# Expert rows weighted by VectorE out of PSUM and added to a table of token sums by scatters with addition

### What is the reference?

```python
scores = softmax(z @ gate_w.T)                  # z = layernorm(h), N = 3072 rows
topk_w, topk_idx = top_k(scores, 2)
topk_w = topk_w / (topk_w.sum(-1, keepdims=True) + 1e-20)
keep = position of the choice within its expert < capacity
comb[n, topk_idx] += topk_w * keep
g, u = z @ we_gate[e].T, z @ we_up[e].T
eo = (silu(g) * u) @ we_down[e].T
y = einsum('neh,ne->nh', eo, comb)
sh = (silu(z @ ws_gate.T) * (z @ ws_up.T)) @ ws_down.T
out = h + y + sh
```

### What does the change do?

The table of places `expert_out` (two rows per token) becomes `token_sums` (one row per token, plus spare rows for empty slots). A staged row now also carries the two weights of its token. SyncE begins the table by storing H (with the shared expert's rows added) batch by batch. All 8 shared batches run ahead of the experts. A unit's rows are read out of PSUM by VectorE, which multiplies them by their weights (`share`) in one instruction, in place of ScalarE's copy; GpSimd scatters them with addition into the sums. The scatters of an expert wait until all those of the expert before have landed, and the marks of the next expert are worked out between the two halves of an expert. The gathers, `combine` and the stores of H are gone; eight copies from DRAM to DRAM make the output. The `expert_out` table is no longer zeroed at the start.

```diff
-SH_FIRST = 7
+SH_FIRST = B
...
-ROWS = TOPK * TOK
+ROWS = 1 + TOK + CAP
...
-            for rows in (xs, eo):
+            for rows in (xs,):
...
-            G.iota(rt["home_i"][:], pattern=[[2 * TB * P, B], [2, TB]], base=-OUT_OF_RANGE, channel_multiplier=2 * TB).then_inc(homes_made, 1)
+            G.iota(rt["home_i"][:], pattern=[[SEQ, B], [P, TB]], base=1, channel_multiplier=1).then_inc(homes_made, 1)
...
-            act.wait_ge(counted, 1)
+            act.wait_ge(weighed, TOPK)
...
         link(V.reciprocal(col(den), col(den)))
+        for k in range(TOPK):
+            V.tensor_tensor(col(wgt[k]), col(top[k]), col(den), ALU.mult).then_inc(weighed, 1)
...
-        link(V.tensor_tensor(w, col(top[k]), col(den), ALU.mult))
-        link(V.tensor_tensor(w, w, kp, ALU.mult))
...
-    for c, x in ((D, rt["home"]), (D + 1, rt["who"][0])):
+    for c, x in ((D, rt["home"]), (D + 1, rt["who"][0]), (D + 2, rt["wgt"][0]), (D + 3, rt["wgt"][1])):
...
                     sp.wait_ge(turned, 2 * e - 2)
                     sp.wait_ge(out_found, e - 1)
+                    sp.wait_ge(parts_found, 2 * e - 2)
                 sp.dma_start(xin[q][:], xs_rows[e]).then_inc(xin_loaded[q], 16)
+
+            def begin_sums(b):
+                sp.wait_ge(rows_read, job_s(b) + 1)
+                sp.dma_start(sum_rows[b], H[:, b * TB:(b + 1) * TB, :]).then_inc(begun, 16)
 
             sp.wait_ge(sh_lo, 2)
             load_weights(1, 1, False)
+            for b in range(IN_DRAIN + 1):
+                begin_sums(b)
             for q in range(4):
                 sp.wait_ge(scat[q], 16 * TB * TOPK * (B // 4))
             load_tokens(0, 0, False)
             load_tokens(1, 1, False)
+            for b in range(IN_DRAIN + 1, B):
+                begin_sums(b)
             for e in range(2, NE):
                 load_weights(e, e % 2, True)
                 load_tokens(e, e % 2, True)
             for q in range(2):
                 sp.wait_ge(y_stored[q], 16 * XT * (UNITS // 2))
             for b in range(B):
-                sp.dma_start(rows_of[b].rearrange("p t k d -> p (t k d)"), eo_rows[b]).then_inc(gath[b], 16)
-            for b in range(B):
-                sp.wait_ge(comb, TB * TOPK * (b + 1))
-                sp.dma_start(out[b].rearrange("(t p) d -> p t d", p=P), H[:, b * TB:(b + 1) * TB, :]).then_inc(stored, 16)
+                sp.dma_start(out[b], sums[1 + b * SEQ:1 + (b + 1) * SEQ, :]).then_inc(stored, 16)
...
+            G.iota(spare_i[:], pattern=[[XP, 2 * XT]], base=1 + TOK, channel_multiplier=1).then_inc(spare_made, 1)
+            pool.wait_ge(spare_made, 1)
+            G.tensor_copy(spare[:], spare_i[:]).then_inc(spare_made, 1)
+            pool.wait_ge(spare_made, 2)
+
+            def find(e):
+
+                q = e % 2
+                marks = lambda c: xin[q][:, :, c]
+                pool.wait_ge(xin_loaded[q], 16 * (e // 2 + 1))
+                G.tensor_scalar(empty[:, q, :], marks(D), 0.0, None, ALU.is_equal).then_inc(empty_found, 1)
+                G.tensor_scalar(is_first[:, q, :], marks(D + 1), float(NE - e), None, ALU.is_equal).then_inc(order_found, 1)
+                pool.wait_ge(empty_found, e + 1)
+                G.tensor_tensor(aside[:, q, :], empty[:, q, :], spare[:], ALU.mult).then_inc(aside_found, 1)
+                pool.wait_ge(order_found, e + 1)
+                G.tensor_scalar(is_second[:, q, :], is_first[:, q, :], -1.0, 1.0, ALU.mult, ALU.add).then_inc(other_found, 1)
+                G.tensor_tensor(share0[:, q, :], is_first[:, q, :], marks(D + 2), ALU.mult).then_inc(parts_found, 1)
+                pool.wait_ge(aside_found, e + 1)
+                G.tensor_tensor(row[:, q, :], aside[:, q, :], marks(D), ALU.add).then_inc(row_found, 1)
+                pool.wait_ge(other_found, e + 1)
+                G.tensor_tensor(share1[:, q, :], is_second[:, q, :], marks(D + 3), ALU.mult).then_inc(parts_found, 1)
+                pool.wait_ge(row_found, e + 1)
+                if e >= 2:
+
+                    for h in range(2):
+                        pool.wait_ge(y_stored[h], 16 * XT * (e - 1))
+                G.tensor_copy(out_row[:, q, :], row[:, q, :]).then_inc(out_found, 1)
+                pool.wait_ge(parts_found, 2 * e + 2)
+                G.tensor_tensor(share[:, q, :], share0[:, q, :], share1[:, q, :], ALU.add).then_inc(share_found, 1)
+
+            def add_rows(e, h):
+
+                u = 2 * e + h
+                pool.wait_ge(rows_read, job_e(0, u) + 1)
+                for t in range(XT):
+                    G.indirect_dma_start(
+                        out=sums[:, :], out_offset=bass.IndirectOffsetOnAxis(ap=out_row[:, e % 2, h * XT + t:h * XT + t + 1], axis=0),
+                        in_=y_out[h][:, t, :], in_offset=None, bounds_check=ROWS - 1, oob_is_err=True, compute_op=ALU.add).then_inc(y_stored[h], 16)
+
+            find(0)
+            pool.wait_ge(begun, 16 * B)
             for e in range(NE):
-                marks = lambda c: xin[e % 2][:, :, c]
-                pool.wait_ge(xin_loaded[e % 2], 16 * (e // 2 + 1))
-                G.tensor_scalar(first[:, e, :], marks(D + 1), float(NE - e), float(OUT_OF_RANGE), ALU.is_equal, ALU.add).then_inc(first_found, 1)
-                pool.wait_ge(first_found, e + 1)
-                G.tensor_tensor(row[:, e, :], first[:, e, :], marks(D), ALU.add).then_inc(row_found, 1)
-                pool.wait_ge(row_found, e + 1)
-                G.tensor_copy(out_row[:, e, :], row[:, e, :]).then_inc(out_found, 1)
                 pool.wait_ge(out_found, e + 1)
-                for h in range(2):
-                    u = 2 * e + h
-                    pool.wait_ge(rows_read, job_e(0, u) + 1)
-                    for t in range(XT):
-                        G.indirect_dma_start(
-                            out=eo[:, :], out_offset=bass.IndirectOffsetOnAxis(ap=out_row[:, e, h * XT + t:h * XT + t + 1], axis=0),
-                            in_=y_out[h][:, t, :], in_offset=None, bounds_check=ROWS - 1, oob_is_err=False).then_inc(y_stored[h], 16)
+                if e:
+
+                    for h in range(2):
+                        pool.wait_ge(y_stored[h], 16 * XT * e)
+                add_rows(e, 0)
+                if e + 1 < NE:
+                    find(e + 1)
+                add_rows(e, 1)
...
-            def combine(b):
-                dve.wait_ge(gath[b], 16)
-                dve.wait_ge(rows_read, job_s(b) + 1)
-                for k in range(TOPK):
-                    if k:
-                        dve.wait_ge(comb, TB * (TOPK * b + k))
-                    for t in range(TB):
-                        i = b * TB + t
-                        V.scalar_tensor_tensor(out=H[:, i, :], in0=rows_of[b][:, t, 1 - k, :], scalar=wgt[k][:, i:i + 1],
-                                               in1=H[:, i, :], op0=ALU.mult, op1=ALU.add).then_inc(comb, 1)
-
+            def y_of(i, r):
+
+                dve.wait_ge(rows_ready, job_e(i, r) + 1)
+
+                dve.wait_ge(y_stored[r % 2], (i * 2 + r // 2) * (16 * XT))
+                dve.wait_ge(share_found, expert(i, r) + 1)
+                c = r % 2 * XT
+                V.tensor_tensor(y_out[r % 2][:], rowsO[0:XP, 0:XT * D].rearrange("p (t d) -> p t d", t=XT),
+                                share[:, xin_of(r), c:c + XT].unsqueeze(2).to_broadcast([XP, XT, D]), ALU.mult).then_inc(rows_read, 1)
...
                 units(dve, step)
-                last_batches()
+                y_of(0, UNITS - 2)
+                y_of(0, UNITS - 1)
 
             def step(i, r):
                 if exists(i, r + 1):
                     x_low_e(i, r + 1)
-                else:
-                    x_low_s(SH_FIRST)
+                if exists(i, r - 2):
+                    y_of(i, r - 2)
...
-            def y_of(i, r):
-
-                act.wait_ge(rows_ready, job_e(i, r) + 1)
-
-                act.wait_ge(y_stored[r % 2], (i * 2 + r // 2) * (16 * XT))
-                A.activation(y_out[r % 2][:].rearrange("p t d -> p (t d)"), rowsO[0:XP, 0:XT * D], ACT.Copy).then_inc(rows_read, 1)
...
-                for b in range(SH_FIRST, B):
-                    for j in range(SB):
-                        hidden_s(b, j)
-                    if b > SH_FIRST:
-                        down_s(b - 1)
-                down_s(B - 1)
```

More of the change, by code:

```diff
@@ L62, with ssm_phase @@
 assert XT * XP == HALF and 2 * HALF == CAP
-def ssm_phase(nc, io, scratch, per, xs, eo):
+def ssm_phase(nc, io, scratch, per, xs):
     with ExitStack() as ctx:
@@ L496, in attention @@
         masks_made, route_step, r_exp, prefix = sem("masks_made"), sem("route_first"), sem("r_exp_first"), sem("prefix_first")
-        counted = per["counted"]
+        counted, weighed = per["counted"], sem("weighed_first")
         routed, z_rows = per["routed"], per["z_rows"]
@@ L543, in gpsimd @@
             for x in ring:
-                G.memset(x[:, :, :, D + 2:XW], 0.0).then_inc(homes_made, 1)
```

(53 more changed lines are left out.)

### What does the profiler show before the change?

One profiled execution on the slowest core, in us unless ns is written; L12 is line 12 of the kernel. 1 busy time (PEld: TensorE's weight loads), 2 busy tenths in 40 slices (PEclk: granted clock), 3 DMA queues, 4 the chain that ended last, 5 costly groups with the idle time before them and its releaser, 6 DMA issues.

```text
span 625.2 us, 11862 instructions
## 1 busy us (share of the span) xinstructions
PE 484.3 (77%) x4596; PEld 459.7 (74%) x4596; DVE 431.2 (69%) x1106; ACT 299.2 (48%) x537; POOL 143.7 (23%) x169
## 2 busy tenths in 40 slices
PE   0024451557999999999998899999999999999930
PEld 0023440457899999999998899999998888889930
DVE  4999872566789879788688656554755655556367
ACT  1611212544787786786893745543343344343300
POOL 1000001100000000000001764361045655546600
PEclk9999999857999999999996889999999999999985
DMA  5997315315021030220001321128426544651188
GB/s 132 415 419 265 90 37 168 48 14 169 9 26 18 10 25 10 18 26 2 0 2 61 107 99 55 55 82 164 110 91 170 114 117 114 162 121 52 48 329 277
DMA packets 39194, 66.13 MB, mean 106 GB/s; under 512 B 13940, under 2 KB 30968, under 8 KB 38888
## 3 DMA queue, kind: packets, MB, share of 16 engines
q1 hardware_dynamic: 29496, 49.29, 25.4%
q0 software_dynamic: 8576, 16.01, 11.3%
q10 hardware_dynamic: 1072, 0.15, 0.1%
HBM read 32.69 MB, written 34.44 MB: 107 GB/s over the span
## 4 chain that ended last, share of the span: by engine, by line
PE 46%; DMA 10%; DVE 9%; issue 7%; POOL 6%; ACT 4%; POOLq 0%; SPq 0%; DVEq 0%; ACTq 0%
DMA xin<-expert_rows 7%; PE blocks L934 7%; PE blocks L936 6%; PE blocks L935 6%; POOL expert_out L1396 5%; PE blocks L1675 4%; PE blocks L1676 3%; PE blocks L1677 3%; DVE H L1471 2%; PE turn L923 2%; PE rows L1700 2%; PE rows L1702 2%; PE rows L1701 2%; PE rows L929 2%; PE turn L1728 2%
## 5 line engine op out<-in xcount | busy, mean ns | idle before, releaser
L1396 POOL DMA_INDIRECT expert_out<-y_out,out_row x64 | 73.4, 1147 | 80.5 <-ACT y_out L1599 63.5
L372 PE MATMUL psK<-pw_re,l 64*32 64x64 f32 x896 | 26.5, 310 | 64.7 <-DVE pw_im L319 38.5
L1217 POOL DMA_INDIRECT expert_rows<-ring,slot_in x48 | 49.6, 1034 | 102.1 <-DVEq L731 68.6
L1577 ACT ACTIVATE silu_g<-blocks 128x384 f32<-128x384 f32 (+1 forms) x64 | 33.9, 530 | 71.9 <-PE blocks L1677 71.9
L372 PEld LDWEIGHTS psK<-pw_re,l 64*32 64x32 f32 x896 | 18.1, 140 | 67.3 <-issue 67.3
L1675 PE MATMUL blocks<-job_x_hi,ex_w 128*128 128x480 f32 x128 | 49.9, 390 | 0.0
L934 PE MATMUL blocks<-h_hi,w 128*128 128x384 f32 x128 | 45.2, 353 | 5.0 <-DVE w L591 4.5
L1677 PE MATMUL blocks<-job_x_hi,ex_w 128*128 128x480 f32 x128 | 48.9, 382 | 0.0
L1676 PE MATMUL blocks<-job_x_lo,ex_w 128*128 128x480 f32 x128 | 48.7, 380 | 0.0
L1675 PE MATMUL blocks<-job_x_hi,sh_w 128*128 128x384 f32 x128 | 45.6, 356 | 2.2 <-DVE act_a L1426 2.2
L549 POOL DMA_DIRECT2D H<-in_ln_bias x8 | 10.5, 1313 | 158.3 <-ACT xn L765 158.3
(11 more groups left out here) (234 smaller groups left out, 1501.3 us busy)
## 6 DMA issues: line engine op xcount, KB each, us to landing
expert_rows<-H SPq DMA_DIRECT2D x10, 816.0 KB, 17.9
xin<-expert_rows SPq DMA_DIRECT2D x8, 1020.0 KB, 7.8
raw<-in_ex_w SPq DMA_DIRECT2D x8, 768.0 KB, 9.5
expert_out<-H SPq DMA_DIRECT2D x7, 816.0 KB, 22.4
H<-in_ln_bias POOLq DMA_DIRECT2D x8, 384.0 KB, 7.4
out<-H SPq DMA_DIRECT2D x8, 384.0 KB, 6.5
raw<-in_raw_w SPq DMA_DIRECT2D x1, 2304.0 KB, 10.9
raw<-expert_out SPq DMA_DIRECT2D x3, 768.0 KB, 10.3
```

The source lines that it names most:

```text
L372: mm = pe.matmul(psK[32 * j:32 * j + 32, half, k % 4, g * NB:(g + 1) * NB], l4[o][r, slot, col].rearrange("p c a -> p (c a)"), (pw_re, pw_ ...
L1217: G.indirect_dma_start(out=xs[:, :], out_offset=bass.IndirectOffsetOnAxis(ap=slot_in[:, k, b * TB + t:b * TB + t + 1], axis=0), in_=z_stag ...
L1396: G.indirect_dma_start(out=eo[:, :], out_offset=bass.IndirectOffsetOnAxis(ap=out_row[:, e, h * XT + t:h * XT + t + 1], axis=0), in_=y_out[ ...
L1577: A.activation(silu_g[par][:, 0:w], psGU[:, 2 * par, 0:w], ACT.Silu).then_inc(silu_ready, 1)
```

### What were the times without the change?

| what | value |
|---|---|
| median of 3 executions | 625.76 us (625.49 to 628.75) |
| profiled execution | 626.97 us, span 625.2 us |
| TensorE busy | 484.3 us (77%) |
| VectorE busy | 431.2 us (69%) |
| ScalarE busy | 299.2 us (48%) |
| GpSimd busy | 143.7 us (23%) |
| `expert_out` scatters (line 1396) | 64, 73.4 us busy |
| DMA, bytes moved | 66.13 MB |

### Did it help?

New time over old: 1.0364, so slower.

The changed kernel takes 649.78 us (median of 4 executions, 649.13 to 650.6) beside 626.87 us for the kernel before on the same chip: a ratio of 1.0364, 95% interval 1.0329 to 1.0399. The profiled execution has a span of 647.4 us against 625.2 us.

The account below looks back on a forecast made before the run. Inside the experts a loop ending in a load sets the pace, behind them DMA then VectorE; -4 + 13 - 29 + 10.5 + 3 = -6.5 us gives 619 us, range 607 to 636, faster by over 0.5% with 0.65.

Parts of the forecast that it names:

- The price of one scatter with addition: GpSimd between experts: each scatter 1.15 us busy plus 0.3 us between, so four take about 6 us; landing 3 to 4 us.
- 3 us of lag: New wait between experts: 17.5 to 18.5 us per expert, just about TensorE's pace, so +3 us was added.
- The rival named in the prediction: Wait between experts: adding scatters landing in 7 us or more lag 20 us, ending near 639 us; chance of slower 0.24.
- The load of an expert leaving the loop: Expert loop: earlier marks take the load out, about 0.7 us for each of 6 rounds, -4 us.
- The shared batch moved ahead: Ahead of the experts: the last shared batch pushes their last rows back by its TensorE work, +13 us.
- The tail: Behind the experts: gather, combining and store gone, 29 us; a 3.1 MB DRAM copy instead, about 10.5 us.
- VectorE's reading of the rows: VectorE in the expert units: room for some 1.2 us more per unit, being busy 22 of 40 us.

### Why was the prediction wrong?

It forecast 619 us, faster; the kernel takes 649.78 us, 3.64% slower. The main cause: an indirect DMA with addition holds GpSimd for 1.60 us where a plain one takes 1.00 us, and the wait for the scatters of the expert before makes eight of them, the marks and a landing one chain, so that a round of one expert takes 21.5 us instead of 18.1 us. With the addition taken out, and every wait left in, the changed kernel took 620.48 us; with the wait moved back by one expert (two tables of sums used in turn), and every addition left in, 629.29 us. Plain scatters brought the round to 17.9 us and two tables to 18.5 us, so either cure removes most or all of the 23.5 us that seven rounds had cost.

- **The price of one scatter with addition: the step that failed.** The prediction took the plain scatter's durations (1.15 us busy on average, 0.3 us between) for a scatter with addition, with no reason given, and put its caution on the landing alone, at 3 to 4 us. The landing was right: GpSimd waited 3.9 us for it. The issue was not: with addition it is 1.60 us in the median (1.65 on average) and the gap still 0.30 us, so four take 7.6 us and not 6. Its chain of 17.5 to 18.5 us per expert becomes 8 x 1.91 = 15.3 us of scatters, about 2.4 us of marks, and 3.9 us of idle waiting for the landing: 21.6 us, and 21.5 us were measured. The sum had 3 us of lag for this; the seven rounds took 23.5 us more than before.
- **The last expert.** Left out of the sum. Its eight scatters are issued behind one another at 1.91 us, and from the first of them to the issue of the copies out pass 17.4 us instead of 11.4 us: 6 us more. The two tables don't cure this (17.1 us); plain scatters nearly do (12.0 us).
- **The rival named in the prediction.** A scatter with addition that lands in 7 us or more was to make each round 3 us longer and the time 639 us. It had the right chain (from expert to expert, paced by the stores) but the wrong quantity: the median landing is 3.9 us, and it is GpSimd's issue that makes the chain long. That a round did grow by about what it said (3.4 us) is luck.
- **What the addition changes in the DMA.** The Trainium skill, in "Collectives: The Full Stack", section "The bandwidth ceiling: the fold count and why AG ≠ RS ≠ AR", says of the reduce-scatter between cores that it is slower than a gather because its add needs two source reads, and not for the adding. That is another operation than this scatter. Here, adding the one argument to the kernel before raised the packets of GpSimd's queue from 8576 to 14720 at the same bytes (16.01 and 16.02 MB). No row tells whether the further packets are reads, and why the issue is longer stays open: that it comes from having more packets to prepare is a guess that no run tested.
- **The load of an expert leaving the loop.** Foreseen at -4 us, as 0.7 us for each of six rounds of 18.8 us beside 18.1 us of TensorE's own (38.2 of 40 us of such a round is 18.0 us). With plain scatters the seven rounds took only 1.6 us less than before, 17.9 instead of 18.1 us each. The first six of the kernel before, which have a load to wait for, averaged (569.01 - 457.31) / 6 = 18.6 us, and with plain scatters 18.4 us. TensorE's waits for the load, 3.9 us before, were gone, but its idle time in the seven rounds fell only from 5.1 to 3.5 us.
- **The shared batch moved ahead.** Foreseen at +13 us, measured at +9.4 us at the experts' first scatter (466.7 against 457.3 us). The price of the batch was right: TensorE's stretch of shared batches ran from 334.4 to 438.4 us before and from 329.7 to 446.3 us after, 12.6 us more. It began 4.7 us earlier, which no run explains; in the kernel before with addition alone it began at 330.3 us too.
- **The tail.** Foreseen at 29 us out and 10.5 us in, so -18.5 us; measured 29.5 and 12.8 us, so -16.7 us. The 3.1 MB from DRAM to DRAM took 2.3 us longer than foreseen. This part of the change does what it should: with plain scatters, which leave the sums out, the kernel ended 5.0 us under the kernel before.
- **VectorE's reading of the rows.** Held to be affordable, and it is: 1.22 us each, and with ScalarE copying the rows instead the kernel took 649.52 us. With plain scatters, and VectorE still reading the rows, TensorE was busy for 121.49 of the 125 us of the seven rounds. The waits on VectorE were for the stores, and they moved to ScalarE with the copy.
- **The wait itself.** It can't just be dropped, as two experts add to the rows of one token. The Trainium skill, in "DMA: Bandwidth & Descriptors", section "Rules for kernel authors", says that an accumulating DMA reads its destination and writes it later, so that another write that lands in between is lost, and that one has to wait for the earlier DMA. No run here tried the kernel without the wait on one table.

The account of the spans closes: 9.4 + 23.5 + 6.0 - 16.7 = 22.2 us, and 647.4 - 625.2 = 22.2 us. Against the prediction's sum, the scatters' 23.5 - 3 + 4 (the load's gain, which was inside the rounds) = 24.5 us and the last expert's 6.0 us are the cost that it lacked, and the shared batch's 9.4 - 13 = -3.6 us and the tail's -16.7 + 18.5 = 1.8 us nearly cancel: 28.7 us, the distance from the foreseen -6.5 us to 22.2 us. The times lie 30.8 us apart (619 and 649.78 us); 1.1 us of the rest is that the kernel before took 626.87 us in this comparison and 625.76 us in the executions that the prediction started from.

### What carries over to other kernels?

Price a DMA that adds by a run of its own, with the one argument changed in the old kernel, before building on it: here that alone cost 15.2 us. When a new order makes transfers wait for each other, write down the whole chain (issues, gaps, small instructions, landing) and compare it with the pace of the limiting engine; here the chain with plain scatters left the round at 17.9 us beside 18.1 us before, so the wait was free, and 0.6 us more on each of eight issues turned it into the limit. Two destinations used in turn took the landing out of the chain, but not the issue time.

### What did the runs show of the hardware?

- An indirect DMA of 120 rows of 1 KB issued by GpSimd: 1.00 us plain and 1.60 us with addition, in the median, the latter in both kernels (in the changed one 1.598 us least, 1.606 median). Some take longer in every run: 2.38 us at most plain in the kernel before, 2.09 us with addition in the changed one and 2.81 us in the kernel before. 0.30 us lie between two issues. The 64 scatters with addition show 6144 packets more in the queue than without, and the landing (median) is 3.9 us in the changed kernel instead of 2.7 us.
- A DRAM to DRAM copy of 3.1 MB in eight DMAs takes 12.8 us from issue to the end of the span, at 246 GB/s over that window.
- TensorE's granted clock, 1.00 in the window from 500 to 540 us before, was 0.96 after, and 0.89 from 565 to 580 us, where TensorE was busy 12.07 of 15 us and had waited for VectorE's reading of the rows and for a load (1.00 is 2.4 GHz; a figure between the two levels is a mean over a stretch); with plain scatters it was 1.00 over the seven rounds. TensorE didn't set the pace there, so this cost nothing that the runs show.
